# A graph network's z pass: halving additions in place of one strided sum over 16 tiles

## What was changed

The sum over the 16 tiles of a half, one VectorE instruction that reads the buffer with the tiles innermost, becomes five: tiles 0 to 7 plus tiles 8 to 15 into a buffer of eight tiles, then 4 on 4, 2 on 2 and 1 on 1 within that buffer, and at last the one left tile onto the totals. Each reads and writes contiguous features. The five stand after five additions in a row, after tiles 2 to 6 of the next half for the plain sum and after 11 to 15 for the squares; before, the sum stood after tile 2 or 14 and the addition to the totals after the next tile. ScalarE may square a half as soon as the first of the five has read it, where it waited for the total before. The buffer lies in a table that is unused in this pass. The sum of all items is the same up to the order of its additions.

```diff
--- before.py
+++ after.py
@@ -1295,8 +1295,8 @@
 
 
 
-        s_dl, s_compared, s_masked, s_in, s_part, s_summed, s_squared = (sem(n) for n in (
-            "z_dst", "z_dst_compared", "z_masks", "z_in_window", "z_half_summed", "z_totals", "z_squared"))
+        s_dl, s_compared, s_masked, s_in, s_part, s_squared = (sem(n) for n in (
+            "z_dst", "z_dst_compared", "z_masks", "z_in_window", "z_half_summed", "z_squared"))
         s_zout = [sem(f"z_out{h}") for h in range(2)]
         s_scores = sem("z_scores")
         no = 4
@@ -1304,11 +1304,12 @@
         onehot_t = onehot[:].rearrange("p (h u) f -> p h (u f)", h=2)
         dl_wide = work_flat[:].rearrange("p (h e) -> p h e", h=2)
         totals = wide[:, 0:2, 0:F]
-        part = wide[:, 2:4, 0:F]
         in_win = sc16[:, 0:2, :]
         low = sc16[:, 2, :]
         PER = HALF // READY_STEP
-        SUM_AFTER, SQUARES_AFTER = 2, HALF - 2
+        FOLDS = HALF.bit_length()
+        FOLD_FROM = (2, HALF - FOLDS)
+        folded = small[:, 0:11, :].rearrange("p k w -> p (k w)")[:, 0:HALF // 2 * F].rearrange("p (u f) -> p u f", f=F)
         PARTS = HALF * P // 512
         ITEMS_PER_PART = HALF // PARTS
         with nc.Block() as block:
@@ -1333,19 +1334,23 @@
                         dve.wait_ge(s_in, q + 1)
                         nc.vector.scalar_tensor_tensor(in_win[:, q % 2, :], d, float(P), low, ALU.is_lt, ALU.mult).then_inc(s_masked, 1)
 
-                def half_sum(q, k):
-                    rows_of = zbuf[:, q % 2, :, 0:F].rearrange("p u f -> p f u")
-                    if k == 0:
-                        dve.wait_ge(s_added, PSLOTS + (q + 1) * HALF)
+                def half_sum(q, k, j):
+                    done = FOLDS * (2 * q + k) + j
+                    if j == 0:
+                        if k == 0:
+                            dve.wait_ge(s_added, PSLOTS + (q + 1) * HALF)
+                        else:
+                            dve.wait_ge(s_squared, q + 1)
+                        of = zbuf[:, q % 2, :, 0:F]
                     else:
-                        dve.wait_ge(s_squared, q + 1)
-                    if q > 0:
-                        dve.wait_ge(s_summed, 2 * q - 1 + k)
-                    nc.vector.tensor_reduce(part[:, k, :], rows_of, AX.X, ALU.add).then_inc(s_part, 1)
-
-                def total(q, k):
-                    dve.wait_ge(s_part, 2 * q + k + 1)
-                    nc.vector.tensor_tensor(totals[:, k, :], totals[:, k, :], part[:, k, :], ALU.add).then_inc(s_summed, 1)
+                        of = folded
+                    if done > 0:
+                        dve.wait_ge(s_part, done)
+                    n = HALF >> j + 1
+                    if n:
+                        nc.vector.tensor_tensor(folded[:, 0:n, :], of[:, 0:n, :], of[:, n:2 * n, :], ALU.add).then_inc(s_part, 1)
+                    else:
+                        nc.vector.tensor_tensor(totals[:, k, :], totals[:, k, :], folded[:, 0, :], ALU.add).then_inc(s_part, 1)
 
                 nc.vector.memset(totals, 0.0)
                 for j in range(PARTS):
@@ -1367,13 +1372,12 @@
                                                        bank[n % Z_BANKS][:, 0:ACW], ALU.mult, ALU.add).then_inc(s_added, 1)
                         if u % ITEMS_PER_PART == 1 and q + 1 < HALVES:
                             compare(q + 1, u // ITEMS_PER_PART)
-                        if q > 0 and u in (SUM_AFTER, SQUARES_AFTER):
-                            half_sum(q - 1, u // SQUARES_AFTER)
-                        if q > 0 and u in (SUM_AFTER + 1, SQUARES_AFTER + 1):
-                            total(q - 1, u // SQUARES_AFTER)
+                        for k in range(2):
+                            if q > 0 and 0 <= u - FOLD_FROM[k] < FOLDS:
+                                half_sum(q - 1, k, u - FOLD_FROM[k])
                 for k in range(2):
-                    half_sum(HALVES - 1, k)
-                    total(HALVES - 1, k)
+                    for j in range(FOLDS):
+                        half_sum(HALVES - 1, k, j)
 
             @block.tensor
             def _(pe):
@@ -1408,7 +1412,7 @@
                     nc.scalar.copy(score_tab[:, q * HALF:(q + 1) * HALF], zbuf[:, h, :, F])
                     nc.scalar.copy(weight_tab[:, q * HALF:(q + 1) * HALF], zbuf[:, h, :, SCW]).then_inc(s_scores, 1)
                     act.wait_ge(s_zout[h], 16 * (q // 2 + 1))
-                    act.wait_ge(s_summed, 2 * q + 1)
+                    act.wait_ge(s_part, FOLDS * 2 * q + 1)
                     z = zbuf[:, h, :, 0:F]
                     nc.scalar.activation(z, z, ACT.Square).then_inc(s_squared, 1)
                 for h in range(2):
```

## What the kernel has to compute

```python
hihj = jnp.concatenate([x[src], x[dst]], axis=-1)
exp_e = jnp.exp(_silu(_bn(hihj @ Wf + bf, f_gamma, f_beta)))
we = weight[src] * exp_e
a = we / segment_sum(we, dst)[dst]
z = jnp.einsum('ed,hdk->ehk', hihj, Wg) + bg
z = _silu(_bn(z, g_gamma, g_beta))      # _bn: mean and variance over all edges
msg = (a[:, :, None] * z).reshape(E, -1)
out = _bn(segment_sum(msg, dst), n_gamma, n_beta) + x
```

## The kernel as it stood

| | |
|---|---|
| median of 3 runs | 11491.87 us (11479.35 to 11529.43) |
| profiled execution, its own time | 11486.07 us |
| its span | 11484.2 us |
| busy: GpSimd | 8542.1 us, 74% |
| busy: TensorE matmul | 5725.8 us, 50% |
| busy: VectorE | 3997.0 us, 35% |
| busy: ScalarE | 1131.4 us, 10% |
| granted TensorE clock, mean | 0.598 |
| z pass: first to last start of its gathers | 8592.2 to 10574.7 us |
| z pass: last addition to the totals starts | 10599.1 us |

### Its profile

How to read it: one execution, slowest core, us unless ns; L and a number is a source line. 1 busy time by engine, 2 the same in 40 slices (tenths; PEclk the granted TensorE clock), 3 DMA queues, 4 the chain that set the end, 5 groups by cost and what they waited for, 6 DMA issues and landing times. The chain is left out here.

```text
span 11484.2 us, 100211 instructions
## 1 busy us (share of the span) xinstructions
PE 5725.8 (50%) x26093; PEld 5134.0 (45%) x26093; DVE 3997.0 (35%) x11841; ACT 1131.4 (10%) x2002; POOL 8542.1 (74%) x9018
## 2 busy tenths in 40 slices
PE   2777777843333344333333433333364444444997
PEld 1677777733333333333333433333353333333665
DVE  3111111111111113111111422222246777777888
ACT  2000000100000001000000200000031111111554
POOL 5777777667777776777777677777757777776998
PEclk5555555665556566555565555656575555555888
DMA  3222222122222222222222122222225555555443
GB/s 95 53 53 53 53 53 53 49 55 53 53 53 53 53 52 59 53 53 53 53 53 52 52 52 53 53 53 53 52 60 155 158 160 164 164 168 144 147 139 120
DMA packets 600922, 904.94 MB, mean 79 GB/s; under 512 B 150787, under 2 KB 443643, under 8 KB 573771
## 3 DMA queue, kind: packets, MB, share of 16 engines
q0 software_dynamic: 254048, 522.40, 18.5%
q10 hardware_dynamic: 247712, 225.10, 6.0%
q1 hardware_dynamic: 98667, 151.31, 4.0%
HBM read 749.71 MB, written 150.14 MB: 78 GB/s over the span
## 5 line engine op out<-in xcount | busy, mean ns | idle before, releaser
L420 POOL DMA_INDIRECT rows_buf<-table,tile_cols x6252 | 5953.1, 952 | 1984.4 <-issue 1903.9
L557 PE MATMUL psum<-rows_buf,onehot 128*128 x13312 | 3547.5, 436 | 4155.3 <-SPq L429 3863.8
L557 PEld LDWEIGHTS psum<-rows_buf,onehot 128*128 128x128 f32 x13312 | 2996.3, 322 | 4335.9 <-issue 4335.8
L504 DVE TENSOR_SCALAR onehot<-iota_col,dl_tab 128x128 f32<-128x128 f32 x4992 | 1026.9, 298 | 4833.1 <-PE psum L557 3205.5
L420 POOL DMA_INDIRECT rows_buf<-ptable,tile_cols x1563 | 1507.4, 964 | 494.3 <-issue 476.0
L1388 PE MATMUL psum<-acc,onehot 128*128 x3328 | 878.4, 441 | 1120.1 <-DVE rows_buf L1366 1107.4
L1388 PEld LDWEIGHTS psum<-acc,onehot 128*128 128x128 f32 x3328 | 740.4, 316 | 1257.9 <-issue 1243.8
L504 DVE TENSOR_SCALAR onehot<-iota_col,dl_tab,ew_tab 128x128 f32<-128x128 f32 x1664 | 438.3, 360 | 1521.4 <-PE psum L557 1514.7
L559 PEld LDWEIGHTS psum<-ew_tab,onehot 128*128 128x128 f32 x3328 | 909.2, 333 | 0.0
L530 ACT COPY acc<-psum 128x512 f32<-128x512 f32 (+1 forms) x100 | 57.9, 579 | 7738.1 <-PE psum L557 5801.5
L1498 POOL TENSOR_SCALAR onehot<-iota_col,dl_tab,tile_cols 128x128 f32<-128x128 f32 x936 | 745.9, 812 | 90.1 <-POOLq L1426 45.7
(11 more groups left out here) (280 smaller groups left out, 2636.9 us busy)
## 6 DMA issues: line engine op xcount, KB each, us to landing
work<-dl_rows ACTq DMA_DIRECT2D x104, 1024.0 KB
zrows<-rows_buf ACTq DMA_DIRECT2D x104, 1024.0 KB, 5.5
work<-zrows SPq DMA_DIRECT2D x104, 1024.0 KB, 4.9
rows_buf<-table,tile_cols POOLq DMA_INDIRECT x6252, 2.5
rows_buf<-ptable,tile_cols POOLq DMA_INDIRECT x1563, 2.6
table<-acc SPq DMA_DIRECT2D x42, 448.0 KB, 3.0
ptable<-rows_buf SPq DMA_DIRECT2D x14, 455.0 KB, 4.1
table<-work SPq DMA_DIRECT2D x14, 448.0 KB, 3.0
```

The source lines that it names most:

```text
L420: pool.indirect_dma_start(out=slots[:, t % (groups * GT), 0:width], out_offset=None, in_=tab, in_offset=bass.IndirectOffsetOnAxis(ap=idx_t ...
L504: last = nc.vector.tensor_scalar(onehot[:, q % 2 * HALF + u, :], iota_col[:], dl_tab[:, col:col + 1], ew_tab[:, col:col + 1] if weighted e ...
L557: last = nc.tensor.matmul(held, m, rows_t, start=False, stop=False, skip_group_check=True)
```

## On the chip

Change in run time: +0.85%.

| | before | after |
|---|---|---|
| median of 10 runs | 11486.32 us (11469.09 to 11529.43) | 11584.52 us (11574.7 to 11613.06) |
| ratio, 95% interval | | 1.0085 (1.0071 to 1.01) |
| profiled execution, its own time | 11486.07 us | 11580.24 us |
| VectorE busy | 3997.0 us | 3725.2 us |
| gathers of the z pass, busy | 1507.4 us | 1607.5 us |

A forecast was written before the change was run, and what follows sets the result against it. GpSimd's gathers were taken to bound the z pass. Delays of 208 x 0.30 = 62 us, less 4 us gained after the last gather, added 58 us: 11550 us predicted, 8 times in 10 from 11485 to 11625.

The forecast's parts named there:

- GpSimd bounds the pass: In the z pass, 1563 gathers and their issue fill 2001.7 us; GpSimd never waits for a free slot.
- VectorE's own work is off the path: In the z pass, VectorE reduces in 770.7 us with slack around it, so shortening that work gains only after the last gather.
- the strided sum holds no gather: In the z pass before the change, a gather wholly under the strided sum took 0.94 us, so that sum costs gathers nothing.
- The folds' durations: Folds of 1024, 512, 256 and 128 columns: 1.21, 0.68, 0.41 and 0.28 us; with the total 2.86 us replacing 3.97.
- The time exposed after the last gather: At the end of the z pass, about 4 shorter sums gain 4 x 1.1 = 4.4 us.
- The price of a delay: A gather beginning under an addition with two SBUF operands loses the remaining overlap less 0.12 us.
- the mean price of one sum: Gather delay from the five additions replacing one strided sum: taken as 0.30 us, times 208 sums gives 62 us.
- 0.23 us read from one place: A 1.21 us fold put where one strided sum began ends 0.35 us after a gather's start, costing 0.23 us.
- by chance: With a gather every 1.25 us, random placement costs 0.48 us for the first fold and 0.17 together for the smaller ones.
- The prediction's way to the other side: Folds fall mostly between gather starts at nearly no price; with VectorE's tail and fewer comparison clashes, about 11480 us.
- fewer clashes of the comparisons: Part of the case for about 11480 us: VectorE's comparisons in the z pass collide less with gathers; no separate size given.

## Review

### Why the prediction was right in direction and range, and short in size

The prediction said 11550 us, with 11485 to 11625 as the range and slower as the likelier side; the kernel took 11584.52 us against 11486.32, 98.2 us more where 58 were forecast. The direction was held only a little likelier than no change: 0.51 for slower by over 0.5%, 0.45 for within 0.5%.

**The main cause** is that the folds, the four halving additions that replace each strided sum, have two operands in SBUF, and a gather of GpSimd that begins under such an addition is held until the addition is nearly over. GpSimd's gathers pace the pass that forms z. With the folds their busy time rose from 1507.4 to 1607.5 us, at the same count and the same issue time. With the same folds at the same places, each taking its second operand from PSUM (zeros, so that tiles 1 to 15 of each half are missing from the totals), it was 1484.3 us and the kernel took 11472.41 us against 11501.1 us of before. This is what the Trainium skill says in "SBUF — State Buffer", section "Who interferes with whom": a VectorE instruction with two SBUF inputs contends with a GpSimd instruction that reads SBUF. The trace agrees: a gather that began 1.12 us before such an addition's end took 1.95 us in place of 0.94. That the part of a gather that must wait is the read of its list of rows, which lies in SBUF, was not isolated here.

**That GpSimd bounds the pass and VectorE's own work is off the path: right.** VectorE's busy time fell by 271.8 us and the kernel got slower; ahead of its additions VectorE now waits 932.8 us in place of 565.2, mostly for landed rows. The prediction called all of GpSimd's idle time issue; of the 494.3 us before, 476.0 were, and the other 18.3 us were one wait at the start of the pass, which changes nothing in its sum.

**That the strided sum holds no gather: right.** Before, 610 gathers began under one and lost nothing in all. With the strided sum of the squares moved to where the first fold of the squares stands, and nothing else changed, the kernel took 11497.9 us against 11491.7 us. The same section of "SBUF — State Buffer" in the Trainium skill states that this reduction never contends on this chip; the trace agrees, with those 610 gathers.

**The folds' durations: right.** Estimated at 1.21, 0.68, 0.41 and 0.28 us from two additions of other sizes, they took 1.215, 0.681, 0.416 and 0.282 us. The time exposed after the last gather shrank by 24.4 - 20.0 = 4.4 us, as forecast.

**The price of a delay: right as a rule.** A gather loses what is left of the addition when it begins, less about 0.12 us: with 1.12 us left it took 1.01 us more than 0.94, with 0.18 us left 0.06 us more.

**The step that was mis-sized is the mean price of one sum, taken as 0.30 us**, between 0.23 us read from one place and 0.65 us by chance. No row gave the 0.30; it was a choice between the two. Measured, the mean was 100.1 / 208 = 0.48 us: 69.8 us under the first folds (1024 columns), 14.0 under those of 256, 11.4 more than before under comparisons and 4.0 more under the additions to the totals. Chance, at 0.65 x 208 = 135 us, would have been as far off on the other side.

Two terms made the difference to 0.30. First, the place: the 0.23 us held where it was read, behind a comparison and one addition (20.0 / 104 = 0.19 us for the first fold of the plain sums), but the folds of the squares stand elsewhere, and their first fold cost 49.8 / 104 = 0.48 us, the figure of chance by coincidence, as the next lines show. Second, the chain: a gather that begins under a comparison stays out when a fold follows directly, so 53 gathers lost 32.0 us where the comparisons alone would have held them 14.7. The fold of 512 columns, by contrast, cost 0.4 us of the 26 that chance gives ((0.68 - 0.12)^2 / 2.5 x 208), because the first fold has already pushed the gathers away from it: with the second operand of the first fold alone in PSUM it cost 20.4 us. Even the 0.19 us was no property of its place: with the folds of the squares moved one tile earlier, the first fold of the squares fell to 18.7 us in all, but that of the plain sums rose from 20.0 to 41.1 us. The kernel then took 11554.08 us, with gathers of 1583.6 us.

**The prediction's way to the other side, folds between the gathers' starts for nearly nothing, 11480 us,** did not come about: 204 of 208 first folds had a gather begin under them, since one is 1.21 us long and a gather begins every 1.25 us. Its second half, fewer clashes of the comparisons, exists: with the folds' second operand in PSUM it gave gathers of 1484.3 us, 23 less than before (that kernel also used seven PSUM banks in place of eight for TensorE's picks, whose part in this was not isolated).

### What to carry to other kernels

Where GpSimd issues indirect DMAs back to back and paces a stage, cost a VectorE instruction not by its own length but by what it does to a gather that begins under it: here a sum of 3.7 us with one SBUF operand was free, and five additions of 2.9 us with two were not (0.48 us a sum, 0.85% of the kernel). If an instruction is nearly as long as the gathers' period, some gather begins under it wherever it stands, so one place read from a timeline is no price for it; the places move once the delays do. Chance, (length - 0.12)^2 / (2 x period) for each instruction, is a first estimate, and it was high here: it gives 0.65 us a sum where 0.48 was measured, and 0.37 with the folds of the squares one tile earlier ((1583.6 - 1507.4) / 208). With the second operand in PSUM the price was gone.

### What the runs showed of the hardware that was not expected

- The hold isn't handed back between two VectorE instructions without a gap: a gather that began 0.07 us into a comparison of 0.48 us took 1.55 us, since a fold of 0.41 us started directly behind it. Where an addition with one PSUM operand followed, it got in: in the kernel before, a gather that began 0.36 us before a comparison's end took 1.18 us, 0.24 more than 0.94. The timeline of the kernel before:

```profile
9683.26 0.48 DVE L1330 TENSOR_SCALAR onehot<-work,iota_row 128x512 f32<-128x512 f32 x1
9683.38 1.18 POOL L420 DMA_INDIRECT rows_buf<-ptable,tile_cols  x1 [0.30 <-issue]
9683.66 0.34 DVE L1366 SCALAR_TENSOR_TENSOR rows_buf<-rows_buf,sc,psum 128x130 f32<-128x130 f32 x1
```

- Comparisons with one SBUF tensor and a column as scalar hold gathers as well: 231 gathers of the kernel before lost 27.8 us under them.
- The reverse is uneven. In the kernel after, a comparison that began under a gather was itself held (0.59 us in place of 0.48), while all 208 first folds took 1.21 to 1.25 us, also the 54 that began 0.4 to 0.6 us into one. The timeline of the kernel after:

```profile
9616.58 0.95 POOL L420 DMA_INDIRECT rows_buf<-ptable,tile_cols  x1 [0.30 <-issue]
...
9617.19 0.59 DVE L1331 TENSOR_SCALAR onehot<-work,iota_row 128x512 f32<-128x512 f32 x1
...
9617.83 0.94 POOL L420 DMA_INDIRECT rows_buf<-ptable,tile_cols  x1 [0.30 <-issue]
9618.05 1.21 DVE L1351 TENSOR_TENSOR small<-rows_buf 128x1024 f32<-128x1024 f32 x1
```
